# Two transformer layers on eight cores: layer-0 probabilities left unnormalised, attention outputs scaled as they are evicted

## The chip, the cores and the metric

The kernel runs on the 8 cores of one Trainium2 chip, each with 2 of the 16 sequences and no exchange between cores. The metric is the device time in microseconds of the slowest core. PE is TensorE, ACT is ScalarE, DVE is VectorE, POOL is GpSimd; SP is the queue that issues most DMAs. PSUM is eight banks of 128 x 512 float32.

## The reference, cut to what matters

```python
x = x + L0_attn(layernorm(x))       # 16 query heads, 4 key heads, rope, LoRA
x = x + L0_ffn(layernorm(x))        # 8 experts, 2 of them per token
x = x + L1_attn(layernorm(x))       # 16 heads of 8
x = x + L1_ffn(layernorm(x))        # 32 experts, 4 per token, and a shared one

# in L0_attn, per sequence of 256 tokens:
attn = softmax(einsum('bhqd,bhkd->bhqk', q, k) * ATTN_SCALE)
out = einsum('bhqk,bhkd->bhqd', attn, v)
out = out.transpose(0, 2, 1, 3).reshape(b, s, NQ * HD)
return _lora_proj(out, Wo, oA, oB)
```

The softmax divides each row of exponentials by its sum. The sum belongs to a query token, so the division can be made on the probabilities or, later, on the output of that token and head.

## The kernel before, in words

Each engine runs one list of steps, written out by hand as a string of names: `TENSOR_ORDER`, `SCALAR_ORDER`, `VECTOR_ORDER`, `POOL_ORDER`. An engine never changes places in its list; a step waits on semaphores for what other engines give it, and everything behind it on that engine waits too. SP issues its DMAs in the order of the code, waiting likewise.

Layer-0 attention takes the first third of the program. A core has 2 sequences of 16 heads, so 32 heads, `i` = 0 to 31. The steps of one head:

- `roped` (PE, L542 to L544): three matmuls for the projection and three for its swapped twin, split into a high and a low part; `spin` (DVE L1399) multiplies by cosines and sines, then `sum`, `high`, `low` (POOL L1223, L1234, L1247; the first three on ACT and DVE) make the rotated query or key.
- `scores` (PE L638): two heads at once, 12 matmuls.
- `max` (DVE L1450), `exps` (ACT L1069): row maxima, then two tiles of exponentials with their row sums in `psums`; `inv` (DVE L1461): the reciprocals, `rsums`.
- `scale` (ACT L1076; of every fourth head one tile on POOL, L1240): the exponentials, 128 x 256 twice, times the reciprocals, in place.
- `turnp` (PE L547): four transposes into PSUM bank 4 or 5; `probT` (DVE L1426): that bank into SBUF.
- `outs` (PE L674): for four heads at once, probabilities times values, into bank 6 with the tokens along the free axis; `pair` (ACT L1085): bank 6 into `aT`. The next `outs` waits for it, as there is one bank 6.

After 16 heads `project0` (PE L686) multiplies `aT` by the output weights, a norm and the router follow, and `up0`, `down0` (PE L542 to L544 and L730, with Gelu on ACT L1110) are the experts. `project0` of the second sequence waits for the last `pair`. The weights of layer 0's projections are split at the start: `highw` (ACT L1032, L1033) and `loww` (POOL L1213, L1215); the swapped twin takes the two 32-wide halves of a head in exchanged order. `foldw` and `foldo` (PE L572, L586) fold the LoRA weights in. SP also loads weights piece by piece into `stage` (L510), the 2 MB of `w2_0` in one DMA (L512); POOL loads `w_h` (L1291).

```python
def scale_prob(i):
    act.wait_ge(rsum_ready, i + 1)
    for t in range(T - 1 if by_pool(i) else T):
        act.activation(prob[:, i % 4, t, :], prob[:, i % 4, t, :], ACT.Copy,
                       scale=rsums[:, i % 4, t:t + 1]).then_inc(prob_ready, 1)
```

Of the kernel before, what the change touches and what calls it, by code (L numbers as in the profile page):

```python
# [53 lines left out]
NFAST, NFASTW = 3, 0  # L54
ROPED_BANK = [7, 6, 5]
# [8 lines left out]
SHARED = 4  # L64
# [19 lines left out]
    "foldw xT0 foldw*2 roped*2 foldw roped*2 foldo*2 values roped foldo scores roped scores foldo roped scores "  # L84
    "xT0 turnp*2 roped scores roped turnp*2 roped scores turnp roped outs scores turnp*2 roped scores turnp "
    "values turnp*2 roped scores turnp roped outs scores turnp roped turnp*2 roped scores turnp roped turnp outs "
    "turnp roped scores*2 turnp roped turnp outs turnp roped turnp*2 scores*2 project0*2 scores turnp*2 outs "
# [10 lines left out]

SCALAR_ORDER = (
    "highw*2 ropek highw*2 high*2 foldo high values exps*2 scale*2 exps*2 foldo scale*2 exps*2 scale exps*2 scale "  # L100
    "exps scale*2 exps scale exps scale values exps scale pair scale exps*3 scale*2 exps*2 scale*2 pair scale "
    "exps*3 pair scale*2 exps scale exps scale*2 exps*2 pair exps scale exps scale*3 exps*2 scale exps scale pair "
# [4 lines left out]

VECTOR_ORDER = (
    "side0*4 sumw side0 rows1 sumw side0 sumw spin*2 side1 sumw spin sum*2 spin low side1 low sum spin side1 low "
    "max*2 spin inv max side1 inv spin max side1*2 max probT inv*2 spin max probT spin max inv probT spin max "  # L110
    "probT inv probT inv max spin max inv max inv probT*2 spin inv max probT inv max*2 probT spin inv probT*2 "
    "max*2 inv spin inv*2 max probT spin inv max probT spin probT inv probT max probT spin max inv probT inv*2 "
    "spin max*4 inv spin probT inv probT*2 spin max*3 probT inv*2 probT side0 inv max inv side0*2 probT side0 "
    "probT inv max side0 max inv probT*2 max inv probT side0 inv probT side0 max side0 probT side0 inv side0*2 "
# [8 lines left out]

POOL_ORDER = (
    "root0 loww*3 sum high loww root1 low load0 sum*2 high low sum high*2 scale low*2 foldo sum*2 high low high "
    "low sum foldo scale low1 sum high low sum low1 high low high sum low high scale low sum high low1 sum low1 "
    "scale sum high low*2 sum high low1*3 high low1 sum scale low sum low high low sum low1*2 high low high low1 "
    "scale low1*2 root0 low scale low1 pads1 load1 low1 pads1 clear1 low1*2 scale padv1 root1 root0 rows1*2 padv1 "
    "clear1 root1 rows1*2 root0 root1")
# [46 lines left out]
def transformer_layers(nc, a, out):  # L176
    with ExitStack() as ctx:
# [34 lines left out]
        wswap_h, wswap_l = w13_h[:, 0:NQKV0 - 256], w13_h[:, NQKV0 - 256:2 * (NQKV0 - 256)]  # L212
# [12 lines left out]
        nmax, psums, rsums = sb("nmax", [P, 4, T]), sb("psums", [P, 4, T]), sb("rsums", [P, 4, T])  # L225
# [36 lines left out]
        def k_alone(s, j):  # L262
# [3 lines left out]
              for n in range(NS)]  # L266
# [13 lines left out]
                 for area in (w2_0[:, :, :].rearrange("p c d -> p (c d)"), probs[:, :])]  # L280
# [35 lines left out]
            "high_ready", "low_ready"))  # L316

        scores_psum = [signal(f"scores_psum{b}") for b in range(2)]
        max_ready, exp_ready, rsum_ready, prob_ready, prob_shared, probT_psum, probT_ready, pair_psum, aT0_ready = map(
            signal, ("max_ready", "exp_ready", "rsum_ready", "prob_ready", "prob_shared", "probT_psum", "probT_ready",  # L320
                     "pair_psum", "aT0_ready"))
        attn0_psum, added0 = signal("attn0_psum"), signal("added0")
# [1606 lines left out]
```

## Time and profile before

| | us |
|---|---|
| median of 3 runs | 229.72 (229.43 to 230.38) |
| span of the profiled execution, slowest core | 228.5 (cores 226.5 to 228.5) |
| around that span, if this execution was like the median | about 1.2 |
| PE busy in the span | 218.7 (96%) |
| DVE, ACT, POOL busy | 174.3, 147.5, 78.2 |

The page of the profile has no time of the profiled execution other than its span, so the 1.2 us around it is the median less the span.

How to read what follows: a row of lines groups instructions by line, engine, operation and tile, with their count, busy time, mean duration, and the idle time of the engine before them with what ended it. A row of the timeline has a start in us, a duration, and what ran. Matmuls are pipelined and their ends are modelled, so durations of neighbours overlap; from one start to the next is what a matmul takes of PE. The granted clock of PE is 1.000 on nearly every core (0.999 on one), that is 2.4 GHz throughout.

### The profile page before, as it was taken

What the parts mean: (1) busy time and instruction counts of PE and PEld (TensorE: products, weight loads), DVE (VectorE), ACT (ScalarE), POOL (GpSimd) and SP (SyncE); (2) the same over time, 40 slices, a digit from 0 to 9 for tenths busy, and PEclk for the clock granted to TensorE, in tenths of its full rate; (3) what the DMA queues carried; (4) which work ended last, traced back from release to release, by engine and by line L of the source; (5) the groups of instructions that cost most, each with busy time, mean ns of one, the idle gap of its engine ahead of it and who ended that gap; (6) DMA issues with size and microseconds to landing.
All of it is one profiled execution on the core that took longest, in us unless ns stands there. A gap on an engine that the chain in (4) does not pass through costs nothing. (4 is left out here: it accounts for less than half of the span.)

```text
span 228.5 us, 5498 instructions; the slowest of 8 cores (226.5 to 228.5 us)
## 1 busy us (share of the span) xinstructions
PE 218.7 (96%) x1878; PEld 194.2 (85%) x1878; DVE 174.3 (76%) x533; ACT 147.5 (65%) x380; POOL 78.2 (34%) x130
## 2 busy tenths in 40 slices
PE   7998998999999899999999999989999899999995
PEld 5897887788797589999999999966777689899995
DVE  5799999698779972656557067995699899998592
ACT  2558999899879872489634734768767945734420
POOL 5679997999986901100010220011100001000000
PEclk9999999999999999999999999999999999999999
DMA  5899970020300599802500211301000008701950
GB/s 109 249 105 314 357 253 8 3 77 14 98 14 23 189 288 292 278 10 72 225 0 0 49 46 34 153 0 26 23 0 4 3 7 188 182 0 36 243 121 23
DMA packets 7368, 23.53 MB, mean 103 GB/s; under 512 B 1781, under 2 KB 3470, under 8 KB 6574
## 3 DMA queue, kind: packets, MB, share of 16 engines
q1 hardware_dynamic: 6046, 14.90, 25.2%
q0 software_dynamic: 1120, 8.19, 10.7%
q8 instruction: 15, 0.25, 0.4%
q10 hardware_dynamic: 176, 0.09, 0.2%
q14 instruction: 11, 0.09, 0.1%
HBM read 22.07 MB, written 0.33 MB: 98 GB/s over the span
## 5 line engine op out<-in xcount | busy, mean ns | idle before, releaser
L1110 ACT ACTIVATE h_area<-bank,b 128x256 f32<-128x256 f32 x64 | 25.5, 474 | 22.8 <-PE bank L730 11.6
L730 PE MATMUL bank<-w,h_area 128*128 128x128 f32 x256 | 32.5, 275 | 0.0
L1069 ACT ACTIVATE probs<-bank,nmax 128x256 f32<-128x256 f32 x64 | 29.4, 469 | 4.2 <-DVE nmax L1450 3.8
L730 PEld LDWEIGHTS bank<-w,h_area 128*128 128x128 f32 x256 | 30.6, 192 | 0.0
L1155 ACT ACTIVATE k_area<-bank,b 128x256 f32<-128x256 f32 x34 | 15.8, 474 | 18.1 <-PE bank L544 16.5
L1207 POOL TENSOR_TENSOR rstd<-var,minus_half 128x2 f32<-128x2 f32 x8 | 5.6, 704 | 62.1 <-DVE var L1368 62.1
L542 PE MATMUL bank<-xT_l,w_h 128*128 128x256 f32 x88 | 26.2, 298 | 0.5 <-DVE w L1745 0.5
L1076 ACT ACTIVATE probs<-probs,rsums 128x256 f32<-128x256 f32 x56 | 24.9, 506 | 1.4 <-DVE rsums L1461 1.3
L544 PE MATMUL bank<-xT_h,w_h 128*128 128x256 f32 x88 | 24.8, 282 | 0.0
L1450 DVE TENSOR_REDUCE nmax<-bank 128x2 f32<-128x512 f32 x32 | 21.1, 679 | 2.7 <-PE bank L638 2.7
L1127 ACT ACTIVATE probs<-bank 128x512 f32<-128x512 f32 x32 | 18.5, 598 | 7.0 <-PE bank L827 5.7
L542 PE MATMUL bank<-xT_l,w_0h 128*128 128x256 f32 x64 | 19.9, 311 | 0.0
L543 PE MATMUL bank<-xT_h,w_l 128*128 128x256 f32 x68 | 19.2, 282 | 0.0
L547 PE MATMUL bank<-ident,probs 128*128 128x128 f32 x128 | 18.3, 278 | 0.6 <-ACT probs L1076 0.6
L544 PE MATMUL bank<-xT_h,w_0h 128*128 128x256 f32 x64 | 18.1, 282 | 0.0
L542 PEld LDWEIGHTS bank<-xT_l,w_h 128*128 128x128 f32 x88 | 16.8, 191 | 1.5 <-DVE w L1745 0.9
L543 PE MATMUL bank<-xT_h,w_0l 128*128 128x256 f32 x64 | 18.0, 282 | 0.0
L547 PEld LDWEIGHTS bank<-ident,probs 128*128 128x128 f32 x128 | 13.9, 140 | 3.9 <-ACT probs L1076 2.0
L1723 DVE TENSOR_REDUCE k_area<-bank 128x2 fp32r<-128x512 f32 x16 | 10.8, 687 | 8.3 <-PE bank L795 8.2
L928 PE MATMUL bank<-w,h_area 128*128 128x128 f32 x136 | 17.0, 275 | 0.0
L544 PEld LDWEIGHTS bank<-xT_h,w_h 128*128 128x128 f32 x88 | 16.7, 190 | 0.0
L928 PEld LDWEIGHTS bank<-w,h_area 128*128 128x128 f32 x136 | 16.1, 192 | 0.0
(225 smaller groups left out, 573.5 us busy)
## 6 DMA issues: line engine op xcount, KB each, us to landing
w_h<-in_w POOLq DMA_DIRECT2D x1, 2176.0 KB, 12.2
stage<-in_w SPq DMA_DIRECT2D x4, 544.0 KB, 10.1
stage<-in_w SPq DMA_DIRECT2D x4, 512.0 KB, 7.2
w<-in_w SPq DMA_DIRECT2D x1, 2048.0 KB, 21.0
w_0h<-in_w POOLq DMA_DIRECT2D x1, 2048.0 KB, 16.3
w_0l<-cw_rows SPq DMA_DIRECT2D x8, 256.0 KB, 5.5
wqkv<-in_zeros POOLq DMA_DIRECT2D x1, 1536.0 KB, 17.5
wqkv<-cw_rows SPq DMA_DIRECT2D x6, 256.0 KB, 5.2
```

The source lines that it names most:

```text
L542: pe.matmul(dst, lh, rl, start=True, stop=False)
L543: pe.matmul(dst, ll, rh, start=False, stop=False)
L544: return pe.matmul(dst, lh, rh, start=False, stop=True)
L547: return pe.transpose(dst, block_in, ident[:, :])
L730: mm = pe.matmul(bank[4 + ee % 2][:, t * D:(t + 1) * D], hT[:, (ee % 2) * 4 + c, t * P:(t + 1) * P], w2_0[:, 4 * (ee % E0) + c, :], start= ...
L928: mm = pe.matmul(down_out(s, t), h1T[:, x % 4, j, t * P:(t + 1) * P], w2_1[:, c, :], start=(n == 0 and (s == 1 or t == 0)), stop=last, ski ...
L1069: act.activation(prob[:, i % 4, t, :], s_bank(i)[:, t * S:(t + 1) * S], ACT.Exp, bias=nmax[:, i % 4, t:t + 1], accum_out=psums[:, i % 4, t ...
L1076: act.activation(prob[:, i % 4, t, :], prob[:, i % 4, t, :], ACT.Copy, scale=rsums[:, i % 4, t:t + 1]).then_inc(prob_ready, 1)
L1110: act.activation(hT[:, c % 8, :], bank[n % 2][:, c % 2 * S:(c % 2 + 1) * S], ACT.Gelu, bias=b1_0[:, c % C0:c % C0 + 1]).then_inc(hid0_read ...
L1127: act.activation(probT1[:, u % NP1, :, :].rearrange("p k s -> p (k s)"), bank[u % 2][:, :], ACT.Exp).then_inc(exp1_ready, 1)
L1155: act.activation(silu1[:, q % 3, :], bank[UP1_BANK[q % 3]][:, 0:S], ACT.Silu, bias=b13[:, 0, c:c + 1]).then_inc(silu_ready, 1)
L1450: dve.tensor_reduce(nmax[:, i % 4, :], s_bank(i)[:, :].rearrange("p (t s) -> p t s", t=T), AX_X, ALU.max, negate=True).then_inc(max_ready, 1)
```

## The change

The exponentials are no longer scaled: `scale` is gone from ACT and POOL, and `turnp` waits for the exponentials alone. The row sums of four heads are inverted at once (`inv`, 8 instead of 32). SP stores those 128 x 8 reciprocals into a DRAM buffer laid out by head and token (`sums`, one DMA of 4-byte pieces), and reads them back so that each of 64 partitions gets the row of a head (`rows`, two DMAs, into one of three places in `w2_1`). `pair` moves from ACT to DVE and multiplies bank 6 by these rows as it evicts it (`divide_pair`). Of the 32 `probT` copies 12 go to ACT (heads with `i % 8` in 1, 4, 7), 20 stay on DVE. Rope keeps its pairs next to each other, so the swapped weights are read with neighbours exchanged, not halves. The load of `w2_0` is cut into four, and SP gets an order of its own. All five orders are new, in every part of the program.

```diff
+NROWS = 3
-SHARED = 4
+HEADS_BY_ACT = tuple(i for i in range(NS * NQ) if i % 8 in (1, 4, 7))
...
 SCALAR_ORDER = (
-    "highw*2 ropek highw*2 high*2 foldo high values exps*2 scale*2 exps*2 foldo scale*2 exps*2 scale exps*2 scale "
+    "highw*2 ropek highw*2 high*2 values high foldo exps*4 foldo exps probT exps*2 probT exps*5 probT exps values "
...
+SYNC_ORDER = (
+    "w2_0 sums w2_0*2 stage*2 rows sums rows sums rows sums rows stage*2 sums w2_0 sums rows*2 sums rows sums "
+    "stage*2 rows stage*3")
...
+        rsum_rows = w2_1[:, NS * T:NS * T + 4 * NROWS, :].rearrange("p (n c) d -> p n (c d)", n=NROWS)
+        sum_rows = [nc.dram_tensor(f"sum_rows{m}", (4, S), F32, kind="Internal").ap() for m in range(NS * NQ // 4)]
...
-        def by_halves(w):
-            return w.rearrange("p (h a d) -> p h a d", a=2, d=HALF)
+        def by_pairs(w):
+            return w.rearrange("p (d a) -> p d a", a=2)
...
+                def store_sums(m):
+
+                    sp.wait_ge(rsum_ready, m + 1)
+                    sp.dma_start(sum_rows[m].rearrange("i (t p) -> p i t", p=P), rsums[:, m % 2], allow_slow_non_contiguous=True)                        .then_inc(sums_stored[m % 2], 16)
+
+                def load_rows(m):
+
+                    sp.wait_ge(sums_stored[m % 2], 16 * (m // 2 + 1))
+                    if m >= NROWS:
+
+                        sp.wait_ge(aT0_ready, m - NROWS + 1)
+                    for b in range(2):
+                        sp.dma_start(rsum_rows[HD * b:HD * (b + 1), m % NROWS, :].rearrange("p (q s) -> p q s", q=2),
+                                     sum_rows[m][b:4:2, :].partition_broadcast(HD))                            .then_inc(rsum_loaded[m % NROWS], 16)
...
                 def turn_prob0(i):
-                    by_act, shared = scaled(i)
-                    pe.wait_ge(prob_ready, by_act)
-                    if by_pool(i):
-                        pe.wait_ge(prob_shared, shared)
+                    pe.wait_ge(exp_ready, T * (i + 1))
...
                 def exps(i):
...
-                        act.wait_ge(rsum_ready, i - 3)
+                    if i >= 8:
+
+                        act.wait_ge(rsum_ready, i // 4 - 1)
...
-                def scale_prob(i):
-                    act.wait_ge(rsum_ready, i + 1)
...
-                def copy_pair(m):
-                    act.wait_ge(pair_psum, m + 1)
...
+                def copy_probT(i):
+                    act.wait_ge(probT_psum, i + 1)
...
+                    act.activation(probT(i).rearrange("p k s -> p (k s)"), bank[4 + i % 2][:, :], ACT.Copy)\
+                        .then_inc(probT_shared, 1)
...
+                def divide_pair(m):
+
+                    dve.wait_ge(pair_psum, m + 1)
+                    dve.wait_ge(rsum_loaded[m % NROWS], 32 * (m // NROWS + 1))
...
+                    j = 2 * m % NAT
+                    dve.tensor_tensor(aT[:, j:j + 2, :].rearrange("p n s -> p (n s)"), bank[6][:, :],
+                                      rsum_rows[:, m % NROWS, :], ALU.mult).then_inc(aT0_ready, 1)
...
+                def invert0(m):
+                    dve.wait_ge(exp_ready, 8 * (m + 1))
+                    if m >= 2:
+
+                        dve.wait_ge(sums_stored[m % 2], 16 * (m // 2))
+                    dve.reciprocal(rsums[:, m % 2], psums[:, m % 2]).then_inc(rsum_ready, 1)
```

How the instructions move is read at two places.

**SP, and DVE at the first division.** SP before, from the expert weights on (`stage` and `w2_0` are loads of weights):

```order
L510 DMA stage<-in_w1_0 128x1024 x2
L512 DMA w2_0<-in_w2_0 128x4096
L510 DMA stage<-in_w1_0 128x1024 [waits low_made] x2
L510 DMA stage<-in_wqkv1 128x384 [waits low_made]
L510 DMA stage<-in_w13 128x1088 [waits low_made] x4
```

SP now, the same stretch as far as the second group of heads:

```order
L546 DMA w2_0<-in_w2_0 128x1024
L525 DMA sum_rows0<-rsums 128x8x1 [waits rsum_ready]
L546 DMA w2_0<-in_w2_0 128x1024 x2
L520 DMA stage<-in_w1_0 128x1024 x2
L534 DMA w2_1<-sum_rows0 64x2x256 [waits sums_stored0]
L534 DMA w2_1<-sum_rows0 64x2x256
L525 DMA sum_rows1<-rsums 128x8x1 [waits rsum_ready]
L534 DMA w2_1<-sum_rows1 64x2x256 [waits sums_stored1]
L534 DMA w2_1<-sum_rows1 64x2x256
```

DVE now, from the first reciprocals to the first division (L1461; L1477 are row maxima, L1450 copies of turned exponentials, L1423 rope products):

```order
L1485 RECIPROCAL rsums<-psums 128x8 [waits exp_ready]
L1423 TENSOR_TENSOR rope_area<-bank7,k_area 128x512 [waits sum_ready,roped_psum]
L1450 COPY h_area<-bank4 128x512 [waits wq_low,probT_psum]
L1477 TENSOR_REDUCE nmax<-bank3 128x2 [waits exp_ready,scores_psum1]
...
L1477 TENSOR_REDUCE nmax<-bank0 128x2 [waits exp_ready,scores_psum0]
L1477 TENSOR_REDUCE nmax<-bank1 128x2 [waits exp_ready,scores_psum1]
L1461 TENSOR_TENSOR aT_area<-bank6,w2_1 128x512 [waits rsum_loaded0,pair_psum]
L1477 TENSOR_REDUCE nmax<-bank2 128x2 [waits exp_ready,scores_psum0]
L1450 COPY h_area<-bank4 128x512 [waits pair_psum,probT_psum]
```

The reciprocals of the first four heads stand behind seven row maxima, the first division behind fourteen. The read of those reciprocals stands on SP behind four loads of 512 KB that wait for nothing, issued right after the store. Whatever stands behind a division on DVE waits with it.

**PE and SP at the end of the attention.** PE before, from the last `outs` (L674) to `project0` of the second sequence (L686), with `up0` in triples L542 to L544 and `down0` as L730:

```order
L674 MATMUL bank<-probs,v_area 64x256 x8
L542 MATMUL bank<-xT_l,w_0h 128x256
...
L544 MATMUL bank<-xT_h,w_0h 128x256
L686 MATMUL bank<-wo,aT_area 128x128 x8
L730 MATMUL bank<-w_0,h_area 128x128 x4
L686 MATMUL bank<-wo,aT_area 128x128 x8
```

PE now (L707 `outs`, L764 `down0`, L719 `project0`):

```order
L707 MATMUL bank<-probs,v_area 64x256 x8
L576 MATMUL bank<-xT_l,w_0h 128x256
...
L578 MATMUL bank<-xT_h,w_0h 128x256
L764 MATMUL bank<-w_0,h_area 128x128 x4
L576 MATMUL bank<-xT_l,w_0h 128x256
...
L578 MATMUL bank<-xT_h,w_0h 128x256
L764 MATMUL bank<-w_0,h_area 128x128 x4
L719 MATMUL bank<-wo,aT_area 128x128 x16
```

SP now, at the last reciprocals:

```order
L525 DMA sum_rows7<-rsums 128x8x1 [waits rsum_ready]
L520 DMA stage<-in_wqkv1 128x384 [waits low_made]
L520 DMA stage<-in_w13 128x1088 [waits low_made]
L534 DMA w2_1<-sum_rows7 64x2x256 [waits aT0_ready,sums_stored1]
L534 DMA w2_1<-sum_rows7 64x2x256
```

Between the last `outs` and `project0` PE had one `up0` (six matmuls), and now has two and two halves of a `down0`. The read of the last reciprocals stands behind a load of 544 KB.

## Rows read from the trace of the kernel before

**Rows 1.** The page: span, and busy time of each engine.

```profile
span 228.5 us, 5498 instructions; the slowest of 8 cores (226.5 to 228.5 us)
PE 218.7 (96%) x1878; PEld 194.2 (85%) x1878; DVE 174.3 (76%) x533; ACT 147.5 (65%) x380; POOL 78.2 (34%) x130
```

**Rows 2.** Windows: stretch, its length, busy us of each engine (instructions), clock, DMA.

```profile
21.00:81.00 60.00, 57.37 (x525) 46.30 (x523) 52.77 (x127) 54.92 (x184) 53.69 (x87) 1.00 0.35 115
81.00:143.00 62.00, 62.00 (x537) 60.94 (x536) 34.63 (x127) 34.56 (x76) 5.61 (x11) 1.00 0.38 116
143.00:226.00 83.00, 79.74 (x693) 70.26 (x691) 69.66 (x238) 47.90 (x96) 4.13 (x7) 1.00 0.27 67
```

**Rows 3.** Timeline of PE: first scores, one stretch amid the attention, project0, first up0.

```profile
15.62 0.99 PE L638 MATMUL bank<-kT_area,w_l 64*128 64x256 f32 x12
...
48.01 0.98 PE L638 MATMUL bank<-kT_area,w_l 64*128 64x256 f32 x12
48.92 0.66 PE L547 MATMUL bank<-ident,probs 128*128 128x128 f32 x4
49.33 0.37 PE L542 MATMUL bank<-xT_l,wqkv 128*128 128x256 f32 x1
...
50.13 0.60 PE L547 MATMUL bank<-ident,probs 128*128 128x128 f32 x4
50.66 1.95 PE L674 MATMUL bank<-h_area,v_area 128*64 128x256 f32 x16
52.54 0.66 PE L547 MATMUL bank<-ident,probs 128*128 128x128 f32 x4
...
62.88 3.84 PE L686 MATMUL bank<-wo,aT_area 128*128 128x128 f32 x32
...
80.82 0.37 PE L542 MATMUL bank<-xT_l,w_0h 128*128 128x256 f32 x1
```

**Rows 4.** Waits of PE up to 81 us: total us, times, longest.

```profile
PE bank L638 <- POOL w_l L1247: 0.8, 1, 0.8
PE bank L547 <- ACT probs L1076: 0.6, 2, 0.3
```

**Rows 5.** Lines of ACT up to 81 us: the scaling of the exponentials.

```profile
L1076 ACT ACTIVATE probs<-probs,rsums 128x256 f32<-128x256 f32 x56 | 24.9, 506 | 1.4 <-DVE rsums L1461 1.3
```

**Rows 6.** Timeline of ACT: one pair, four scalings, a head's exponentials, a table load.

```profile
53.64 0.59 ACT L1085 ACTIVATE aT_area<-bank 128x512 f32<-128x512 f32 x1
54.11 1.70 ACT L1076 ACTIVATE probs<-probs,rsums 128x256 f32<-128x256 f32 x4
55.71 0.47 ACT L1069 ACTIVATE probs<-bank,nmax 128x256 f32<-128x256 f32 x1
...
56.16 0.47 ACT L1069 ACTIVATE probs<-bank,nmax 128x256 f32<-128x256 f32 x1
...
81.88 1.28 ACT L1110 ACT_TABLE_LOAD   x1
```

**Rows 7.** Lines of DVE up to 81 us: row maxima, half of the copies, the reciprocals.

```profile
L1450 DVE TENSOR_REDUCE nmax<-bank 128x2 f32<-128x512 f32 x32 | 21.1, 679 | 2.7 <-PE bank L638 2.7
L1426 DVE COPY h_area<-bank 128x512 f32<-128x512 f32 x16 | 10.8, 679 | 2.2 <-PE bank L547 2.2
L1461 DVE RECIPROCAL rsums<-psums 128x2 f32<-128x2 f32 x32 | 4.6, 153 | 0.1
```

**Rows 8.** Lines of POOL up to 81 us: its share of the scaling, the swapped low weights.

```profile
L1240 POOL TENSOR_SCALAR probs<-probs,rsums 128x256 f32<-128x256 f32 x8 | 7.4, 926 | 1.4 <-DVE rsums L1461 1.4
L1215 POOL TENSOR_TENSOR w_h<-h_area,w_h 128x256 fp32r<-128x256 f32 (+1 forms) x4 | 3.7, 934 | 0.0
```

**Rows 9.** DMA: issues with count, KB each, median us to landing; loads into stage.

```profile
cw_rows<-cwT SPq DMA_DIRECT2D x2, 32.0 KB, 2.1
w_0l<-cw_rows SPq DMA_DIRECT2D x8, 256.0 KB, 5.5
DMA to landing us min/median/max: 3.5/5.7/16.7
```

More of the change, by code:

```diff
@@ L124 @@
-POOL_ORDER = (
[L125 to L129, printed above, removed]
+    "foldw xT0 foldw*3 roped*4 foldo values roped foldo scores roped scores foldo roped foldo turnp xT0 scores "
@@ new lines @@
+    "turnp roped scores roped turnp*2 roped turnp scores roped turnp*2 scores roped turnp*2 outs scores*2 values "
+    "turnp*2 roped outs roped turnp*2 roped turnp scores*2 roped turnp*2 roped outs roped turnp*2 roped scores*2 "
+    "outs turnp*2 roped turnp*2 scores*2 turnp project0*2 turnp outs scores turnp*2 turn2 scores turnp*2 outs "
[9 rows of a table added]
+SCALAR_ORDER = (
+    "highw*2 ropek highw*2 high*2 values high foldo exps*4 foldo exps probT exps*2 probT exps*5 probT exps values "
+    "exps probT exps*2 probT exps*3 probT exps probT exps*4 probT exps*3 probT exps probT exps*4 probT*2 up0*2 "
[4 rows of a table added]
@@ L410, in probT, with by_act, copied @@
             return probT_of[i // 4 % 2][:, i % 4]
-        def by_pool(i):
-            return i % SHARED == SHARED - 1
-        def scaled(i):
-            return (T * (i + 1) - (i + 1) // SHARED, (i + 1) // SHARED)
+        def by_act(i):
+            return i in HEADS_BY_ACT
+        def copied(i):
+            n = sum(by_act(k) for k in range(i + 1))
+            return (probT_shared, n) if by_act(i) else (probT_ready, i + 1 - n)
         def pair_of(p):
@@ L505, in _, with load_stage @@
                 sp.dma_start(b2_1[0:2 * E1 + 1, :], a["b2_1"]).then_inc(consts_loaded, 16)
-                for n, (_, _, src, width) in enumerate(pieces):
+                def load_stage(n):
+                    _, _, src, width = pieces[n]
                     if n >= 2:
@@ L510, in _ @@
                     sp.dma_start(stage[:, n % 2, 0:width], src).then_inc(stage_loaded[n % 2], 16)
-                    if n == 1:
-                        sp.dma_start(w2_0[:, :, :], a["w2_0"]).then_inc(w2_0_loaded, 16)
+                def store_sums(m):
[8 more added lines that the diff above has]
+                                     sum_rows[m][b:4:2, :].partition_broadcast(HD))                            .then_inc(rsum_loaded[m % NROWS], 16)
+                for what, n in pieces_of(SYNC_ORDER):
+                    if what == "sums":
+                        store_sums(n)
+                    if what == "rows":
+                        load_rows(n)
+                    if what == "stage":
+                        load_stage(n)
+                    if what == "w2_0":
+                        c = slice(n * C0 // 4, (n + 1) * C0 // 4)
+                        sp.dma_start(w2_0[:, c, :], a["w2_0"][:, c, :]).then_inc(w2_0_loaded, 16)
                 sp.wait_ge(added0, NS)
@@ L653, in turn_prob0 @@
                     if i >= 2:
-                        pe.wait_ge(probT_ready, i - 1)
+                        pe.wait_ge(*copied(i - 2))
                     for t in range(T):
@@ L661, in outputs0 @@
                 def outputs0(m):
-                    pe.wait_ge(probT_ready, 4 * m + 4)
+                    for i in range(4 * m + 3, 4 * m - 1, -1):
+                        if i == 4 * m + 3 or by_act(i) != by_act(i + 1):
+                            pe.wait_ge(*copied(i))
                     pe.wait_ge(v0_ready, 2 * m // (NQ // 2) + 1)
@@ L1032, in high_weights @@
                     act.activation(wqkv0_h[:, plain], wq_raw[:, plain], ACT.Copy).then_inc(wq_high, 1)
-                    act.activation(by_halves(wswap_h[:, swap]), by_halves(wq_raw[:, there])[:, :, ::-1, :], ACT.Copy)\
+                    act.activation(by_pairs(wswap_h[:, swap]), by_pairs(wq_raw[:, there])[:, :, ::-1], ACT.Copy)\
                         .then_inc(wq_high, 1)
@@ L1070, in exps @@
                                        bias=nmax[:, i % 4, t:t + 1],
[L1071 to L1086 removed]
+                                       accum_out=psums[:, i // 4 % 2, i % 4, t:t + 1]).then_inc(exp_ready, 1)
+                def copy_probT(i):
+                    act.wait_ge(probT_psum, i + 1)
+                    if i < 4:
+                        act.wait_ge(wq_low, len(WPIECES))
+                    if i == 3:
+                        act.wait_ge(wo_folded, 1)
+                    if i >= 8:
+                        act.wait_ge(pair_psum, i // 4 - 1)
+                    act.activation(probT(i).rearrange("p k s -> p (k s)"), bank[4 + i % 2][:, :], ACT.Copy)\
+                        .then_inc(probT_shared, 1)
                 def exp_route0(n, seen):
@@ L1330, in _ @@
                         rope_sums(NFAST + n)
-                    if what == "scale":
-                        scale_prob(n)
                     if what == "high":
@@ L1807, in _ @@
                         sum_weights(n)
-                    if what == "loww":
-                        low_weights(n)
                     if what == "spin":
@@ L1816, in _ @@
                     if what == "probT":
-                        copy_probT(n)
+                        copy_probT([i for i in range(NS * NQ) if not by_act(i)][n])
+                    if what == "pair":
+                        divide_pair(n)
                     if what == "max":
@@ L1856, in laid_out @@
     cos, sin = np.cos(ang).astype(f), np.sin(ang).astype(f)
-    rope = np.concatenate([np.tile(cos.T, (4, 1)), np.tile(np.concatenate([-sin.T, sin.T]), (2, 1))], axis=1)
+    rope = np.concatenate([np.tile(v, (2, 1)) for v in (
+        np.repeat(cos.T, 2, axis=0), np.stack([-sin.T, sin.T], axis=1).reshape(HD, S))], axis=1)
     def paired(w):
```

87 lines of the change are left out of this document (28 added, 59 removed), and 43 rows, old and new, of tables (SCALAR_ORDER, TENSOR_ORDER, VECTOR_ORDER).

## The prediction

> **What bounds the kernel now.** I read the page first, then the windows, then the timeline of PE, and last the lines and the timeline of the engines that feed it. On the page PE is busy 96% of 228.5 us and nothing else reaches 80% [rows 1]. The windows say where that is uneven [rows 2]: from 21 to 81 us, the layer-0 attention, four engines are loaded alike, PE 57.4, ACT 54.9, POOL 53.7 and DVE 52.8 of 60 us. From 81 to 143 us PE is busy 62.0 of 62.0 and the others hardly over half. So the experts run at PE's own pace, and whatever the attention ends earlier should reach the end, apart from some idle time after 143 us.
>
> How much can the attention give? By busy time PE idles 2.6 us between 21 and 81 us. The Trainium skill, Trainium Kernel Development and Optimization, section Performance Expectations, calls the busy time of matmuls a bad measure of how near a kernel is to its limit, because they are pipelined; by busy time the kernel could gain 2.6 us here, and by start times 6.3 us. The start times bear the page out in this trace, as follows. From start to start [rows 3] 12 matmuls of `scores` take 0.91 us (48.01 to 48.92), one `turnp` 0.41, one `roped` 0.80, one `outs` 1.88, and 32 plain matmuls of `project0` 3.84, which is 0.12 each. From the first `scores` at 15.62 to the first `up0` at 80.82, 65.2 us, PE issues 16 x 0.91 = 14.6 of scores, 32 x 0.41 = 13.1 of turns, 15 x 0.80 = 12.0 of ropes, 7 x 1.88 = 13.2 of outputs, one `values` of six such matmuls 0.8, `project0` 3.8, and 12 small matmuls 1.4: 58.9 us. The other **6.3 us** are waits, most of them shorter than the modelled tails of the matmuls and so unseen as idle time. Those that are seen end on POOL's low halves (0.8 us) and on ACT's scaled exponentials (0.6 us) [rows 4].
>
> **The change part by part.**
>
> ACT loses 56 scalings. Four take 1.60 us from 54.11 to 55.71, 0.40 each [rows 6], together 22.4 us (their line has 24.9 us of overlapping busy time [rows 5]). It loses 8 pairs at 0.47 (53.64 to 54.11), 3.8 us, and gains 12 copies of the same size from PSUM, 5.6 us. Net 20.6 us less, from an engine that is over nine tenths full: it will have slack.
>
> DVE loses 12 copies at 0.68 [rows 7], 8.2 us, and 24 reciprocals at 0.15, 3.7 us; the eight wider ones I price the same. It gains 8 multiplications of 128 x 512 out of PSUM. No such row exists; the copy of that form, 0.68 us, is the lower bound, and double, if the second operand costs as much, the upper. I take 0.68, as the maxima over the same bank have that price too: 5.4 us. Net 6.4 us less.
>
> POOL loses 7.4 us [rows 8]. At the start its four pieces of low weights now run in one go, with neighbours exchanged instead of halves. The swapped ones take 0.93 us on average [rows 8]; that access is in no row, so between nothing and double, 3.7 us for the four. I take nothing, since the count of elements is what those rows follow, and ACT's swapped reads with it.
>
> PE issues the same matmuls. It no longer waits for a reciprocal and a scaling between exponentials and turns: per head some 0.15 on DVE and 0.80 on ACT leave the chain, and the exponentials can run ahead until their four buffers are full. Of the 6.3 us of waits all may go, or none, if the copies and POOL set the pace. I take half, **3.1 us**: ACT's waits should go whole, but hand-overs from POOL and DVE stay and those two are only an eighth lighter.
>
> SP gets 8 stores, 16 reads and three more loads of `w2_0`. A store writes 1024 pieces of 4 bytes. The nearest row, a 32 KB store to DRAM, lands in 2.1 us [rows 9]; the upper bound is the 5.5 us of the reads that spread a DRAM row over 64 partitions. I take 3.0 for the store, as there is little data in many pieces. A read of 128 KB that waits behind loads of weights has the landing times of `stage` as its bounds, 3.5 to 16.7 us with a median of 5.7 [rows 9].
>
> For groups 2 to 6 there is slack: a group of four heads lasts 8.2 us (65.2 / 8), and its reciprocals come ahead of its last turns. Two places are tight. At the first division, the order puts seven row maxima between reciprocals and division, 7 x 2.0 (65.2 / 32 heads) = 14.3 us. The chain is the store, 3.0, and a read behind four loads of 512 KB; at twice the median that is 11.4, together 14.4: just in time. At the last division, PE has after the last `scores` six turns (2.5), three `outs` (5.6), the router (0.5), four `up0` (3.2) and two half `down0` of 8 plain matmuls (1.9) before it needs the result in `project0`, 13.7 us. The chain is two maxima, 1.4, a head's exponentials, 0.9 (55.71 to 56.16 is half of it [rows 6]), reciprocal 0.2, store 3.0, read 5.7, division 0.7: 11.9 us, so 1.8 us in hand. I charge **0.6 us** for both places, out of 0 to 14.6 (5.4 at the first and 9.2 at the last, if the read takes 16.7).
>
> In `up0` ACT now changes between Exp and Gelu two more times than before, 1.28 us each [rows 6]. It is busy 34.6 of 62 us there [rows 2], so they are hidden; without that cover 2.6 us. Three more issues of `w2_0` are hidden by its use only after the attention.
>
> Sum: 229.7 - 3.1 + 0.6 = **227.2 us**. It is made against the profiled execution, whose 228.5 us of span and about 1.2 around it are the median of 229.72.
>
> **The rivals.**
>
> A, the forecast: waits shrink, divisions come about in time, 225.0 to 228.5.
>
> B: the waits only change their name. PE waits 0.8 us at a time for POOL, whose rope steps are as many as before, and 2.2 us of DVE's idle time end on PE's turns [rows 7]: turns wait for a bank, banks for copies. If POOL's chain and the two banks set the pace, a lighter ACT idles more and the time stays, 229.5. For it: POOL is at 53.7 of 60 us and loses only an eighth. Against it: ACT is fuller and loses over a third.
>
> C, slower: the reciprocals come late. The division waits at the head of DVE's queue, with maxima and copies for other heads behind it; PE runs out of scores and turns, and at the end it stands before `project0`. It decides when the last read lands later than 7.5 us (5.7 + 1.8) after its issue. Halfway to the worst, 9.2 late, the stall is some 5 us: 227.2 - 0.6 + 5.0 = 231.6. For it: loads into `stage` took up to 16.7 us, and the load of 544 KB is ahead of this read on SP. The Trainium skill, DMA: Bandwidth & Descriptors, section Queues, rings and completion order, says that each DMA engine takes descriptors of one issuing queue in ring order, which makes the read start after that load; its Rules for kernel authors also advise against a last dimension with gaps, as it makes one descriptor per element, which is what the store is. No row of this trace has such a store. Against it: the order leaves 13 to 14 us at both places.
>
> D: the change costs at the start what it saves later. Reading exchanged neighbours doubles POOL's swapped weights, 3.7 us on the way to the first ropes: 227.2 + 3.7 = 230.9.
>
> **How the numbers follow.** A measurement tells 0.5%, 1.1 us, from no change: under 228.6 is faster, over 230.9 slower. A has 0.56, of which 0.04 end within the bound. B has 0.20: 0.14 within, 0.03 on either side. C has 0.17: 0.14 slower, 0.03 within. D has 0.07: 0.05 slower, 0.02 within. Faster is 0.52 + 0.03 = 0.55, no change 0.04 + 0.14 + 0.03 + 0.02 = 0.23, slower 0.03 + 0.14 + 0.05 = 0.22. The range starts at 225.0, where 4.7 of the 6.3 us are gained, and ends at 231.8, past the price of C and D; it leaves out the longer stalls and the few cases where nearly all waits go. The likeliest case alone has 225.0 to 228.5.
>
> **What would show it.** Right: between first `scores` and first `up0` some 62 us in place of 65.2; ACT busy about 35 of 60 us there, with idle time ended by maxima; no wait of PE on exponentials; divisions whose idle time before them is a few tenths, and not ended by a DMA. Store and read of a group together 6 to 9 us. Wrong: a wait of DVE's division on the read, or of PE on `aT`, of over 1 us (C); the stage at 65 us with waits on POOL or on copied turns (B); the first `scores` later than 16.5 us (D); less idle in the attention, but all of it lost again after 143 us, by the new order there.

## The result, and the profile after

The changed kernel takes **349.43 us** (median of 5 runs, 347.59 to 356.81) against 229.72: 1.518 times as long, with a 95% interval of 1.514 to 1.522. The prediction was 227.2 us with a range of 225.0 to 231.8. In some runs of the experiments below one or two pairs of neighbouring cores show a lower granted clock and take up to 20 us longer; the ratios leave those runs out, "undisturbed" means the others, and where none was left, spans of the other cores stand in their place.

The page of the changed kernel, span and busy time, which answer to [rows 1], then PE's clock in 40 slices:

```profile
span 347.7 us, 5440 instructions; the slowest of 8 cores (340.5 to 347.7 us)
...
PE 238.9 (69%) x1878; PEld 209.8 (60%) x1878; DVE 170.9 (49%) x505; ACT 130.2 (37%) x330; POOL 72.1 (21%) x122
...
PEclk9999865566967878556958559999999999999999
```

No engine is full any more; DVE and ACT are busy for less than before, in a span that is 119.2 us longer. The windows tell where: from the first `scores` to the first `up0`, from there to the end of the second `project0`, the experts, and the rest (columns as in [rows 2]).

```profile
17.03:167.85 150.82, 76.05 (x576) 61.82 (x577) 51.72 (x102) 38.86 (x143) 47.75 (x80) 0.73 0.38 66
167.85:208.50 40.65, 15.63 (x95) 13.57 (x94) 5.20 (x28) 8.01 (x14) 1.15 (x3) 0.66 0.49 46
208.50:264.50 56.00, 54.97 (x475) 54.57 (x474) 35.49 (x116) 30.26 (x67) 6.95 (x11) 1.00 0.30 88
264.50:345.00 80.50, 77.32 (x664) 67.42 (x662) 66.26 (x231) 46.55 (x93) 4.80 (x8) 1.00 0.29 71
```

The first takes 150.8 us where it took 65.2 [rows 3]. The second takes 40.7 where it took some 9; it holds 14 matmuls more than before, but these are only some 1.7 us at 0.12 each [rows 3]. The two others take about what they did. Who waits there stands in the waits (total us, times, longest) of DVE, ACT and SP:

```profile
DVE aT_area L1461 <- DMA w<-sum_rows: 107.4, 7, 27.5
ACT probs L1105 <- DVE nmax L1477: 88.6, 13, 27.0
...
SPq L534 <- DMA sum_rows<-rsums: 106.9, 7, 24.1
```

Seven of the eight divisions (L1461) wait for their reciprocals, at the head of DVE's queue, with the row maxima behind them, for which ACT's exponentials then wait. SP in turn stands at the read (L534) until the store has landed. SP's timeline shows it without any load around it, a store (L525) and its read at a time:

```profile
80.08 0.38 SPq L525 DMA_DIRECT2D sum_rows<-rsums  x1
95.80 1.22 SPq L534 DMA_DIRECT2D w<-sum_rows  x2
97.06 0.58 SPq L525 DMA_DIRECT2D sum_rows<-rsums  x1
113.56 2.35 SPq L534 DMA_DIRECT2D w<-sum_rows  x2
...
157.47 0.38 SPq L525 DMA_DIRECT2D sum_rows<-rsums  x1
173.57 1.22 SPq L534 DMA_DIRECT2D w<-sum_rows  x2
```

From the issue of a store to that of the read, which waits for nothing else here, pass 15.7, 16.5 and 16.1 us. The same three stores take 8.5 to 25.3 us over the eight cores. A window in the midst of the first:

```profile
81.70:95.70 14.00, 12.34 (x109) 10.16 (x107) 6.71 (x12) 4.90 (x18) 9.83 (x16) 0.90 0.00 1
```

The DMA engines' busy share is 0.00. Of the 1041 DMA packets between 80.0 and 96.0 us, 1040 come before this window, and the one in it is not the store's: the engines are done with the 4 KB, and for 14 us SP still waits for their landing. A group needs 8.2 us of the other engines, and from a store to the next one, with only a read between them, SP now takes some 17 us (80.08 to 97.06).

The first store also holds up loads that are issued behind it:

```profile
26.93 0.41 SPq L525 DMA_DIRECT2D sum_rows<-rsums  x1
27.38 1.05 SPq L546 DMA_DIRECT2D w<-in_w  x2
28.47 18.17 SPq L520 DMA_DIRECT2D stage<-in_w  x2
46.68 1.94 SPq L534 DMA_DIRECT2D w<-sum_rows  x2
```

These 2 MB of weights, and 2 MB that POOL issues at 28.20 us, move at 3 to 8 GB/s from 31 to 46 us and at 333 to 403 from 50 to 60; `stage` and POOL's load land at 58.9 to 62.9 us. In the first experiment below, with larger pieces in the store, the same loads move at 266 GB/s from 31 us on.

The rows of the operations themselves are near what the prediction priced them at (lines, as in [rows 7, 8]; the first from the page, the second from the attention's DVE, the third from the start of POOL):

```profile
L1461 DVE TENSOR_TENSOR aT_area<-bank,w 128x512 f32<-128x512 f32 x8 | 5.5, 692 | 108.6 <-DMA w<-sum_rows 107.4
...
L1485 DVE RECIPROCAL rsums<-psums 128x8 f32<-128x8 f32 x8 | 1.5, 193 | 0.0
...
L1247 POOL TENSOR_TENSOR w_h<-h_area,w_h 128x256 fp32r<-128x256 f32 (+1 forms) x4 | 3.5, 875 | 0.0
```

### The profile page after: what moved, and what is told of

Read it like the earlier page. It is cut to its first block and busy times, and to the rows that moved or that the text cites. A ratio compares the mean times of both kernels' runs of the same rounds, so it can differ in the third digit from the quotient of the medians.

```text
span 347.7 us, 5440 instructions; the slowest of 8 cores (340.5 to 347.7 us)
## 1 busy us (share of the span) xinstructions
PE 238.9 (69%) x1878; PEld 209.8 (60%) x1878; DVE 170.9 (49%) x505; ACT 130.2 (37%) x330; POOL 72.1 (21%) x122
## 5 line engine op out<-in xcount | busy, mean ns | idle before, releaser
L1461 DVE TENSOR_TENSOR aT_area<-bank,w 128x512 f32<-128x512 f32 x8 | 5.5, 692 | 108.6 <-DMA w<-sum_rows 107.4
L707 PE MATMUL bank<-probs,v_area 128*64 128x256 f32 x64 | 14.1, 611 | 37.4 <-DVE aT_area L1461 37.4
L1144 ACT ACTIVATE h_area<-bank,b 128x256 f32<-128x256 f32 x64 | 25.6, 473 | 25.3 <-PE bank L578 19.1
L707 PEld LDWEIGHTS bank<-probs,v_area 128*64 128x64 f32 x64 | 7.9, 221 | 42.0 <-issue 41.1
L764 PE MATMUL bank<-w,h_area 128*128 128x128 f32 x256 | 31.6, 275 | 0.0
L764 PEld LDWEIGHTS bank<-w,h_area 128*128 128x128 f32 x256 | 30.1, 192 | 0.0
L719 PE MATMUL bank<-wo,aT_area 128*128 128x128 f32 x64 | 13.2, 400 | 20.7 <-DVE aT_area L1461 20.7
L719 PEld LDWEIGHTS bank<-wo,aT_area 128*128 128x128 f32 x64 | 12.8, 311 | 21.1 <-DVE aT_area L1461 21.1
L1255 POOL TENSOR_TENSOR k_area<-rope_area 128x256 f32<-128x256 f32 x17 | 12.6, 744 | 44.2 <-DVE rope_area L1423 44.1
L1477 DVE TENSOR_REDUCE nmax<-bank 128x2 f32<-128x512 f32 x32 | 20.7, 679 | 1.0 <-PE bank L672 1.0
L672 PE MATMUL bank<-kT_area,w_l 64*128 64x256 f32 x192 | 16.9, 315 | 5.4 <-issue 4.5
L672 PEld LDWEIGHTS bank<-kT_area,w_l 64*128 64x128 f32 x192 | 14.0, 208 | 8.4 <-issue 7.5
## 6 DMA issues: line engine op xcount, KB each, us to landing
wqkv<-in_zeros POOLq DMA_DIRECT2D x1, 1536.0 KB, 11.1
```

The lines of the kernel that those rows point to most:

```text
L672: mm = pe.matmul(s_bank(2 * p + b)[:, t * S:(t + 1) * S], qT[rows, n, x, t * P:(t + 1) * P], kT[rows, s, c, y, :], start=(k == 0), stop=(k ...
L707: mm = pe.matmul(bank[6][HD * b:HD * (b + 1), p % 2 * S:(p % 2 + 1) * S], v0[:, s, k, 2 * c + b, :], probT(2 * p + b)[:, k, :], start=(k = ...
L719: mm = pe.matmul(dst[:, t * D:(t + 1) * D], aT[:, (NQ // 2 * s + j) % NAT, t * P:(t + 1) * P], wo0[:, j, :], start=(j == 0), stop=(j == NQ ...
L764: mm = pe.matmul(bank[4 + ee % 2][:, t * D:(t + 1) * D], hT[:, (ee % 2) * 4 + c, t * P:(t + 1) * P], w2_0[:, 4 * (ee % E0) + c, :], start= ...
L1144: act.activation(hT[:, c % 8, :], bank[n % 2][:, c % 2 * S:(c % 2 + 1) * S], ACT.Gelu, bias=b1_0[:, c % C0:c % C0 + 1]).then_inc(hid0_read ...
L1477: dve.tensor_reduce(nmax[:, i % 4, :], s_bank(i)[:, :].rearrange("p (t s) -> p t s", t=T), AX_X, ALU.max, negate=True).then_inc(max_ready, 1)
```

## The experiments

**The store in 128 pieces of 32 bytes.**

```diff
-sp.dma_start(sum_rows[m].rearrange("i (t p) -> p i t", p=P), rsums[:, m % 2], ...
+sp.dma_start(sum_rows[m].rearrange("i s -> (i s)").rearrange("(p i t) -> p i t", i=4, t=T), rsums[:, m % 2], ...
```

> The reciprocals of a group are stored as 128 pieces of 32 bytes (each partition's eight side by side) in place of 1024 pieces of 4 bytes; the same 4 KB, the same read, the same waits. The reciprocals then reach other tokens than their own, so the outputs of layer 0's attention are scaled wrongly; nothing else is left out. Theory P (pieces): the store takes some 16 us because each 4-byte piece is written by itself, and what is issued behind it on SP's queue waits for it. Then the store lands within 3 us here, the divisions wait for reads less than 5 us in total in place of 107.4, and the time is 226 to 231 us. Rival F (fixed): a store to DRAM that is waited for takes that long whatever its pieces. Then a store still takes 15 us, and the time is 340 to 350 us. Rival Q (queue): the weight loads around it on SP's queue make the store late. Then it is also 340 to 350 us.

Measured: ratio 1.089 (1.087 to 1.092), 250.3 to 251.4 us undisturbed. F and Q are out as the cause of the main loss: the same 4 KB on the same queue cost some 99 us less. But P had 226 to 231, so something else costs 20 us. SP's timeline, and the wait of the divisions:

```profile
27.98 0.35 SPq L525 DMA_DIRECT2D sum_rows<-rsums  x1
28.37 0.91 SPq L546 DMA_DIRECT2D w<-in_w  x2
29.32 1.82 SPq L520 DMA_DIRECT2D stage<-in_w  x2
31.18 1.86 SPq L534 DMA_DIRECT2D w<-sum_rows  x2
33.09 0.70 SPq L525 DMA_DIRECT2D sum_rows<-rsums  x1
49.92 1.23 SPq L534 DMA_DIRECT2D w<-sum_rows  x2
56.80 0.33 SPq L525 DMA_DIRECT2D sum_rows<-rsums  x1
58.20 1.23 SPq L534 DMA_DIRECT2D w<-sum_rows  x2
```

```profile
DVE aT_area L1461 <- DMA w<-sum_rows: 15.3, 2, 10.3
```

A store alone lands in 1.4 us (56.80 to 58.20). The second store, behind the first read and 2 MB of weights, takes 16.8 us (33.09 to 49.92). The two waits, 10.3 us at the first division and 5.0 us at the last, are the two tight places of the prediction.

**Half as many pieces.** The same line with `"i (p t) -> p i t", t=T`.

> The store writes 512 pieces of 8 bytes (both halves of a sequence side by side) in place of 1024 of 4; the reciprocals again reach other tokens than their own, nothing else is left out. P: the store takes half as long, some 8 us; a group's chain of store, read and issue is then about 14 us where a group needs 8.2 us, so the time falls to 265 to 290 us. F and Q: no change, 340 to 350 us.

Measured: 283 to 293 us, undisturbed 283.3 and 284.8. A store in a quiet stretch takes 8.6 us (its issue at 64.27, the read's at 72.85). This is what P said, and a rival not yet thought of says it too (below).

**The loads first.** SP's order begins with `w2_0*3 stage*2 sums rows` in place of `w2_0 sums w2_0*2 stage*2 rows`.

> The two loads of the second expert weights and the two loads into stage that stood behind the first store are issued ahead of it; the store keeps its 1024 pieces of 4 bytes. P: only the first group gains, whose read no longer stands behind those loads: 330 to 345 us, and every store still takes 15 us or more. Q: the stores get short and the time falls below 300 us. F: 340 to 350 us.

Measured: ratio 1.566 (1.558 to 1.574), 358 to 367 us. The first store takes 17.3 us (27.95 to 45.25), with SP's last load ahead of it landed at 25.45 and none of SP's behind it, so Q is out. That the time rises, by 9 to 13 us in the undisturbed runs, no theory had; SP waits up to 29.4 us for a store here, and why was not tried.

**Stores by themselves.** Ten small transfers behind the last output of the kernel before, each waited for.

```diff
+for n, (dst, src) in enumerate(probes):
+    sp.dma_start(dst, src, allow_slow_non_contiguous=True).then_inc(probed, 16)
+    sp.wait_ge(probed, 16 * (n + 1))
```

> The kernel before, with ten small transfers behind its last output, each issued alone and waited for: 128x8 float32 to DRAM in pieces of 4, 8, 16 and 32 bytes; 512 and 256 pieces of 4 bytes; 1024 pieces of 4 bytes that lie 64 bytes apart in DRAM; the 1024 pieces read back from DRAM; 1024 pieces of 4 bytes from SBUF to SBUF; 8 rows of 128 bytes to DRAM. P: 16, 8, 4 and 2 to 3 us; 8 and 4 us; 16 us; the last 2 us. Rival N (neighbours): pieces that share a stretch of 64 bytes in DRAM wait for one another: the pieces that lie apart take 3 us or less, those side by side 16. F: every store 15 us.

Measured over the eight cores, from issue to issue in SP's timeline: 1024 pieces of 4 bytes 10.9 to 20.8 us; but 1024 pieces that lie 64 bytes apart 3.0 to 3.2 on four cores, and 6.7 to 11.8 on the four others. The stores that took 3 us speak for N and against P. The slow ones look like the neighbouring core's doing: in each pair of cores (0 and 1, 2 and 3, ...) it is the one that is ahead, while the other still writes its 256 pieces side by side, as far as times counted from each core's own start can tell. The 32-byte store likewise took 1.4 to 1.7 us on the core ahead and 9.4 to 10.3 on the other. Of the rest, 512 and 256 pieces of 4 bytes took 8.5 to 10.0 and 8.2 to 11.4 us, where P had 8 and 4; pieces of 8 and 16 bytes took 3.1 to 11.3 and 2.2 to 2.8; the 1024 pieces read back from DRAM took 2.1 to 3.3, and 1024 pieces of 4 bytes within SBUF 2.4. So the same count of 4-byte pieces is cheap where it is not written to DRAM side by side. To keep the neighbouring core's stores further away, the transfers were tried again with ten small reads between them.

**Distances.** The same, with pauses.

> The kernel before, with ten stores to DRAM behind its last output, each waited for, with ten small reads after each so that the neighbouring core has ended its own: 1024, 512 and 256 pieces of 4 bytes side by side in the order of partitions; 1024 pieces of 4 bytes at distances of 8, 16, 32, 64 and 128 bytes; 1024 pieces of 4 bytes side by side, each partition's eight together; 128 pieces of 32 bytes. N: the time follows the number of pieces in a stretch of 64 bytes, not their total: 9 to 20, 9 and 9 us; then 4 to 6, 2.5, 2 to 3, 3 and 3 us; then 9 us or more; then 1.4 us. P: it follows the total: 16, 8 and 4 us; 16 us at every distance; 16 us; 2 us.

Two stores in SP's timeline of the slowest core, with the ten reads that follow each (1024 pieces of 4 bytes at 64 bytes' distance; then each partition's eight pieces side by side, where the view ends after two reads):

```profile
399.27 0.38 SPq L564 DMA_DIRECT2D probe_wide<-ident  x1
402.36 14.78 SPq L568 DMA_DIRECT2D probe_to<-in_ident  x10
...
439.04 0.60 SPq L564 DMA_DIRECT2D probe_rows<-ident  x1
455.73 4.00 SPq L568 DMA_DIRECT2D probe_to<-in_ident  x2
```

From a store's start to that of the first read is what it took: 3.1 and 16.7 us. The least and the most of the eight cores:

| stored to DRAM | us |
|---|---|
| 1024, 512, 256 pieces of 4 bytes side by side | 12.1 to 22.8, 9.8 to 20.8, 8.2 to 17.3 |
| 1024 pieces of 4 bytes, 8 bytes apart | 4.7 to 7.5 |
| 16, 32 bytes apart | 3.5 to 5.2, 2.5 to 3.8 |
| 64, 128 bytes apart | 2.6 to 3.1, 2.9 to 3.9 |
| 1024 side by side, each partition's eight together | 8.7 to 16.7 |
| 128 pieces of 32 bytes side by side | 1.4 |

A quarter of the pieces takes some 0.7 of the time, and all of them at 64 bytes' distance take a quarter or less: what costs is small pieces that fall close together in DRAM. Why they do is not shown. From 32 bytes on, more distance gains little. It is the same when one partition's pieces are the neighbours.

**The pieces apart, inside the kernel.** In front of the store in 32-byte pieces, in the change's own order, a second one:

```diff
+sp.dma_start(apart[m].rearrange("(i p) w -> p i w", p=P)[:, :, 0:1], rsums[:, m % 2]..., ...
```

> The run with 32-byte pieces in the change's own SP order (the reciprocals reach other tokens than their own, nothing else is left out), and with a second store of the same 1024 values ahead of it, in pieces of 4 bytes that lie 64 bytes apart in DRAM, which the read waits for too. P (each small piece costs): the second store takes 15 us or more, and the time is 335 to 350 us. N (neighbours in one stretch of 64 bytes wait for one another): it lands in 3 to 4 us, and the time is 250 to 260 us, near that of 32-byte pieces alone.

Measured: 258.5 and 258.9 us in the undisturbed runs; in a quiet stretch both stores together take 4.6 us (58.68 to 63.30). N holds inside the kernel as well, and P is out there too: 1024 descriptors a group are not what costs 16 us.

**The reads first.** 32-byte pieces, and SP's order changed.

```diff
+"stage*2 w2_0*2 sums rows w2_0 sums rows w2_0 sums rows sums rows stage*2 sums rows sums rows sums rows sums rows stage*5"
```

> As with the pieces of 32 bytes (the reciprocals reach other tokens than their own, nothing else is left out), and SP's order changed: two of the loads into stage and half of the second expert weights go out at the start, and the read of every group stands right behind its store, with at most one load of 512 KB between a read and the next store, and the five late loads into stage behind the last read. Theory L (late reads): what is left of the loss with 32-byte pieces, some 20 us, is the reads of the first two groups behind 2 MB of weights, the last read behind 544 KB, and the half clock of PE after those stalls. Then the time is 225 to 230 us, the divisions wait for reads less than 2 us in total, and PE's clock is 1.0. Rival R (the rest): the 20 us lie in the new orders and steps themselves (copies on ACT, neighbours exchanged, table loads). Then the time stays at 242 to 252 us.

Measured: 255 to 257 us, each time with cores disturbed; the others span 237 to 247, where those of the 32-byte pieces alone span 242 to 250. L gained some 5 us, not 20. On a core of 238.5 us the divisions still waited 7.4 us for reads, in three waits. Two loads of 2 MB that POOL issues, not SP, run beside the first and the last transfers.

**A store that can be read rightly.** The reciprocals turned on DVE in squares of 32 x 32, and four stores of 8 rows of 128 bytes, in the same order of SP.

```diff
+dve.transpose(rsumT[:, m % 2, :], rsums[:, m % 2, :]).then_inc(rsum_ready, 1)
...
+for b in range(4):
+    sp.dma_start(sum_rows[m].rearrange("i (t p) -> (i t) p", p=P)[:, 32 * b:32 * (b + 1)], rsumT[32 * b:32 * b + 8, m % 2, :])...
```

> The changed kernel with SP's order as in the run with the reads first, and with the reciprocals turned on DVE in squares of 32 x 32 ahead of their store, so that a group is stored as four DMAs of 8 rows of 128 bytes; nothing is left out. L: the store lands in 2 to 3 us, DVE pays some 0.3 us a group, and the time is 226 to 231 us, within 1.5 us of the run with 32-byte pieces and the reads first. R: 242 to 252 us. P: as L, for there are 32 pieces in place of 1024.

Measured: ratio 1.076 (1.072 to 1.080), about 247 us: within R's range and far from L's. The time alone does not show R's cause, though. The turn costs 0.21 us a group, and what the narrow store cost is gone, but 12.4 us of waits for reads are left on one core; the run without delivery below prices R's orders and steps at 3.9 us.

**POOL's loads moved.** With the turned store; SP's loads of `w2_0` are moved as well, one behind a read each.

```diff
-low*2 load0 sum*3 ... low1*3 load1 low1*2 padv1 root1
+loww*4 root1 load0 sum ... low1*5 padv1 load1 root1
```

> The kernel with the turned store and the reads first (nothing left out), and with the two loads of 2 MB on POOL's queue moved away from the first and the last reads: the first ahead of the first rope sums, the second behind the first padding of the values, that is behind the attention; SP's loads of the second expert weights stand one behind a read each. L (late reads): the first read and the last store no longer wait behind loads, the divisions wait for reads less than 2 us, and the time is 4 to 8 us under the 247 us of that kernel's undisturbed runs, 239 to 243 us. Rival C2 (PE's clock and the order lose it, not the reads): 245 us or more.

Measured: ratio 1.074 (1.072 to 1.075), 247.3 us, in C2's range. No division waits for a read now on any core, and yet nothing is gained. One reason is a wait that the move itself made, 7.4 to 10.5 us on the eight cores; on core 0:

```profile
DVE w_l L1612 <- DMA w_h<-in_w: 10.5, 1, 10.5
PE bank L790 <- DVE cwT L1617: 10.5, 1, 10.5
```

In the change's order DVE makes a low half of the second layer's weights (L1612), for which the moved load is needed, ahead of the copy of the router weights (L1617), for which PE waits.

**No delivery at all.** What does the rest of the change cost?

```diff
-SYNC_ORDER = ("w2_0 sums w2_0*2 stage*2 rows ...
+SYNC_ORDER = "stage*2 rows w2_0*4 stage*7"
...
+sp.dma_start(rsum_rows[:, 0, :], a["rope"])
...
-dve.wait_ge(rsum_loaded[m % NROWS], 32 * (m // NROWS + 1))
+dve.wait_ge(rsum_loaded[0], 16)
```

> The changed kernel without any delivery of the reciprocals: no store, no read; every division multiplies by one table that is read once at the start, and SP's loads go out early as in the kernel before. The attention outputs are thus not divided by their sums; the reciprocals are still computed. It prices all the rest of the change. Forecast A of the prediction (the lighter ACT and DVE take half of PE's 6.3 us of waits): 226 to 228 us. Rival B (the waits only change their name, POOL and the banks set the pace): 229 to 231 us, with PE's time per scores, turn and output as before. Rival R (the new orders lose time of their own, at the start and after the attention): 232 to 236 us.

Measured: ratio 1.016 (1.013 to 1.018), 234.4 us, as R had it. Its attention, first `scores` to first `up0` on core 0, in the windows, and what ACT and POOL wait for there:

```profile
16.77:78.72 61.95, 61.78 (x577) 50.87 (x577) 51.84 (x102) 38.40 (x143) 49.16 (x81) 1.00 0.32 105
```

```profile
ACT probs L1090 <- DVE nmax L1462: 15.1, 11, 3.2
POOL k_area L1240 <- DVE rope_area L1408: 6.0, 5, 2.3
```

The same stretch of the kernel before, on core 0:

```profile
15.62:80.82 65.20, 62.33 (x573) 50.51 (x573) 57.97 (x139) 58.58 (x196) 59.07 (x93) 1.00 0.40 125
```

It takes 61.95 us, where the prediction had "some 62", with ACT busy 38.4 us in place of 58.6 and idle before the maxima, as foretold. So A's gain is there, but smaller than core 0 makes it look: before, this stretch took 65.2 us on core 0 alone and 63.9 on each of the seven others, and now it takes 61.9 to 62.2 on all. That is 3.2 us on core 0 and 1.7 to 2.0 elsewhere. More than that is lost outside. The first `scores` starts at 16.5 to 21.0 us (14.8 to 16.3 before). On core 6 PE sits before the fourth folding of the LoRA weights, which the new order puts ahead of the first rope:

```profile
12.52 2.07 PE L591 MATMUL bank<-probs 128*128 128x512 f32 x2 [3.63 <-DMA probs<-in_lora_w]
```

Behind the attention PE waits 1.0 us for the router weights on core 0, and from the last `down0` to the end pass 82.6 to 84.5 us, where it was 82.1 to 82.3.

**Two places of the orders put back.** The same, with PE's and DVE's start and DVE's copy of the router weights as before.

```diff
-"foldw xT0 foldw*3 roped*4 foldo values ...
+"foldw xT0 foldw*2 roped*2 foldw roped*2 foldo values ...
-"side0*5 sumw*2 side0 sumw*2 side1 spin side1 sum spin*3 ...
+"side0*5 sumw*2 side0 sumw spin side1 sumw side1 sum spin*3 ...
-... side1*3 side0*3 side1 low1 side1 side0*2 down0 ...
+... side1*3 side0*3 side1*2 side0 low1 side0 down0 ...
```

> The run without delivery (one table in place of the reciprocals; nothing else is left out), with two places of the change's orders put back as they were before: PE makes the first two ropes ahead of the fourth folding of the LoRA weights (DVE its first rope product ahead of the fourth sum of weights), and DVE copies the first router weights ahead of the low half of a piece of the second layer's expert weights. Theory O (orders): the 3.6 us that are lost with a free delivery are lost at these two places, 1 to 3 us at the start and 1.2 us ahead of the first biases. Then the time is 229 to 231.5 us. Rival E (the steps of the attention themselves cost it): 233 to 235 us.

Measured: ratio 1.007 (1.004 to 1.009), 232.1 us, just above O's range: 2.3 of the 3.9 us are those two places. The first `scores` still start at 16.8 to 18.3 us and the end still takes 83.2 to 84.6; the 1.6 us that are left were not followed further.

**All mended.** The turned store, POOL's first load early and its second as soon as the last reciprocals are stored, and both places put back.

> The kernel with the turned store and the loads apart (nothing left out), with the same two places of the orders put back, and with POOL's second load of 2 MB issued as soon as the last reciprocals are stored, not behind the attention. In the run before it PE waited 7 to 11 us for the first router weights, because DVE stood at the low half of those weights until that load had landed; with it earlier and DVE's copy ahead of it that wait goes. Expected 231 to 235 us; 240 us or more if PE's clock or the reads still lose the rest; under 229 us if the delivery costs nothing at all.

Measured: ratio 1.058 (1.055 to 1.062), 244.7 us, worse than the 231 to 235 expected: the reads still lose the rest. The last division now waits for a read that runs beside the 2 MB, on core 1:

```profile
DVE aT_area L1468 <- DMA w<-sum_rows: 5.9, 1, 5.9
```

PE stands 3.9 us before `project0` for it. In this execution the even cores span 236 to 238 us and the odd ones 242 to 243: on the odd ones POOL's load lands 12.9 to 13.7 us after its issue and the division waits 5.9 to 7.6 us, on the even ones 10.3 to 11.1 and 4.3 to 5.4. The edit also made a wait of its own: POOL stands 4.1 to 5.5 us until the last reciprocals are stored, with a low half of `up0`'s weights behind it in its order, and PE waits 1.4 to 2.8 us for that before the first `up0`. As even a free delivery is slower than the kernel before, no version of this was looked for further.

## Why the prediction was wrong

**The step that failed** is "I take 3.0 for the store", between 2.1 and an upper bound of 5.5. It measured 15.7 to 16.5 us on the slowest core with nothing else on the queue, and the prediction let no chance hang on that: C names the store's shape, but prices only a late read. The "upper bound" came from reads of another shape and bounded nothing: the store was foreseen as 1024 pieces of 4 bytes, for which no row existed, and its price was set by how little data it is. The Trainium skill, DMA: Bandwidth & Descriptors, section Specifications, says that below 512 bytes a transfer falls short of the line rate, as the DMA engine then reads, modifies and writes. The runs agree that small pieces are dear, but by their closeness more than their size: pieces of 4 bytes that lie 64 bytes apart land in 2.6 to 3.1 us.

**What it broke.** The prediction gave groups 2 to 6 slack, with a store and a read of 8.7 us (3.0 + 5.7). With 16 us to a store and SP's queue standing meanwhile, no group has any: seven divisions wait, for 107.4 us, where 119.7 were lost. PE's clock adds to it. Before the last `project0` PE sat idle for 15.0 us behind the last division, and its granted clock in the 3 us after that was 0.50, the 1.2 GHz level:

```profile
201.80:204.80 3.00, 3.00 (x14) 3.00 (x15) 2.37 (x19) 2.18 (x4) 0.00 (x0) 0.50 0.04 15
```

**Rival C** named the place and the mechanism, a division at the head of DVE's queue and PE run dry, but saw it at the ends, at 231.6 us. Its one price from rows was good: reads behind loads of weights as slow as 16.7 us [rows 9]; with the narrow store gone the second store took 16.8 us behind such loads and the two tight places 15.3 us together, for which the sum had 0.6.

**Point by point.** The division at 0.68 us a piece: 0.69. The wider reciprocals: 0.19, not 0.15. The exchanged neighbours at no price: the swapped low weights take 3.5 us [rows 8] (3.7), so D's reason is out, though its sign, a first `scores` later than 16.5 us, came true; the start came later for another reason, in part the order of foldings and ropes. ACT's 20.6 us less: 20.2 (58.6 to 38.4 in the attention without delivery). PE's 3.1 us: 3.2 gained on core 0, whose row the prediction used, and 1.7 to 2.0 on the seven others, which had fewer waits to lose; that core 0's 6.3 us stand for the chip was assumed. The changed orders outside the attention, charged with nothing: what they cost is the whole gain and 3.9 us more, of which the runs place 2.3. So without any delivery the change would still not have been faster, and the forecast of a gain would have failed on this term, too.

The sums of the runs: the narrow store some 99 us (349.4 to 250.9), the rest of the delivery some 16 (250.9 to 234.4; 15.3 us of waits for reads in that run, with PE's clock behind them), the rest of the change 3.9. That the 16 are all late reads is not shown: with the loads apart no division waited, and the time was 247.3.

## What to carry to other kernels

Where a new transfer has a shape that no row of the trace has, bound it by its pieces and by where they land, not by its bytes, and let a chance hang on the case that it is several times dearer; better, lay it out so that each partition writes a contiguous stretch. Here that means turning the small tile first, for 0.2 us on DVE. And a round trip through DRAM in the order of a queue can wait for the loads ahead of it there, and for those that other engines issue, so look where these fall, too.

## What the hardware showed unexpectedly

- Small stores that lie close together in DRAM hold each other up: 1024 pieces of 4 bytes take 12.1 to 22.8 us side by side and 2.6 to 3.1 us at 64 bytes' distance. Inside the changed kernel the DMA engines' busy share is 0.00 for 14 of such a store's 15.7 us.
- Such a store holds up loads issued behind it, on its own queue and on POOL's: 3 to 8 GB/s for 15 us on the slowest core (2 to 48 on five others), where loads behind the store in 32-byte pieces moved at 266 GB/s.
- They seem to hold up the neighbouring core's too: its 32-byte store took 9.4 to 10.3 us in place of 1.4. With pauses, the two cores of each pair took 34.3, 35.1, 34.6 and 32.6 us together for 1024 pieces each, though in three of the four pairs one was done in 12.1 to 12.5.
